# Writing q and k halves with 8 transfers per batch instead of 24, rows of maxima queued ahead of the stacks, residual loads issued sooner

## The chip, the cores and the metric

One core of a Trainium2 chip runs the whole program in one launch. The metric is the device time of one execution in microseconds (us), and the time of a kernel is the median over its runs. TensorE is called PE (its weight loads PEld), VectorE DVE, ScalarE ACT, GpSimd POOL and SyncE SP. SP does nothing here but wait and issue DMAs.

## The reference

Sixteen batches of 512 tokens with 256 channels go through an attention block with 16 heads of 16 channels, and the result (8192 tokens) through a mixture of experts, top 2 of 8. All is float32.

```python
qkv = jnp.einsum('bsh,oh->bso', xn, W_qkv) + b_qkv
qkv = qkv.reshape(B, S, 3, NH, HD).transpose(2, 0, 3, 1, 4)
q, k, v = (qkv[0], qkv[1], qkv[2])
scores = jnp.einsum('bhqd,bhkd->bhqk', q, k) / jnp.sqrt(jnp.asarray(HD, x.dtype))
probs = jax.nn.softmax(scores, axis=-1)
ctx = jnp.einsum('bhqk,bhkd->bhqd', probs, v)
ctx = ctx.transpose(0, 2, 1, 3).reshape(B, S, H)
out = jnp.einsum('bsh,oh->bso', ctx, W_out) + b_out
...
x = x + _layernorm(_L0_attn_ref(_layernorm(x, axis=-1), L0_attn_ln_gamma, L0_attn_ln_beta, L0_attn_W_qkv, L0_attn_b_qkv, L0_attn_W_out, L0_attn_b_out), axis=-1)
x = x + _layernorm(_L0_ffn_ref(_layernorm(x, axis=-1), L0_ffn_router_kernel_DE, L0_ffn_kernel_gating_EDF, L0_ffn_kernel_up_EDF, L0_ffn_kernel_down_EFD), axis=-1)
```

## The kernel before

The program has four parts: `prepare_weights`, `attention` (all batches, the first two thirds of the time), `experts` and `finish`. The change is inside `attention`.

Attention works on a batch in 16 steps `s` (here s0 to s15). The 16 heads are four groups `g` of four heads. In each step PE makes four products `sm` (L722, scores whose row maxima DVE takes into `mx`), four products `stp` (L730, transposed scores with the maxima subtracted, which ACT turns into `probs`), and four products `cacc` (L700, context). The `stp` of step s belongs to batch b, group s//4. The `sm` runs two groups ahead: at s0 group 2 and at s4 group 3 of batch b, at s8 group 0 and at s12 group 1 of batch b+1. Between them stand small uses of PE from the table `USES`, among them `("mt", g)`, the transpose of the maxima of group g (L657): `mt` 1 in s0, 2 in s4, 3 in s8, 0 in s12. PE takes all of this in the written order, so one product that waits stops the rest.

Each of q and k is held as a high and a low half (`qk_hi`, `qk_lo`), and the score product contracts over 48 rows: three copies of the 16 channels (for q: hi, hi, lo; for k: hi, lo, hi). These 48 rows are the "stacks" `q_st` and `k_st`, with one slot per group, which PE reads. As they need another layout than the projection gives, they go through DRAM:

- `write_qk(i, c, k)` writes the halves of two groups (c = 0: groups 0 and 1; c = 1: groups 2 and 3), for q (k = 0) and k (k = 1), to `qk_d`: six transfers of 64 partitions x 2 KB.
- `stack(i, g, old)` waits until all writes of its c have landed, then loads group g with four transfers of 48 rows x 4 KB: q and k, each for the partitions from 0 (`a` = 0) and from 64 (`a` = 1). The slot must have been read by the last `stp` of the batch before.
- `max_rows(i, g, n)` brings the maxima into two more rows of `q_st`: once DVE has copied the transpose `mt` out, it writes `mt_d` (L443), waits for that to land, and issues two transfers of 2 rows x 4 KB (L446).

PE waits for all four loads of a group before the first `sm` of that group (`stack_in`), and for its maxima before the first `stp` of it (`m_in`). All these transfers are issued by SP, one after the other, in the order of `body(b)`; a wait there holds back everything behind it. GpSimd has its own list of work per batch: it loads x (`xa`), stores the normalised output for the experts (`xn2_d`, in the trace `xn_d`), loads the residuals `xp` and `yp`, and does small arithmetic in between.

Of the kernel before, what the change touches and what calls it, by code (L numbers as in the profile page):

```python
# [5 lines left out]
F32 = mybir.dt.float32  # L6
# [7 lines left out]
P = 128  # L14
NH = 16
HD = 16
EPS = 1e-5
G = 4
HG = NH // G
VW = 32  # L20
KR = 3 * HD
KM = KR + 2
HALF = 64
# [234 lines left out]
SPREAD = ("stats1", "stats3", "lna")  # L258
CONTEXT_AT = 1
STACK = 4 * 16  # L260
WRITES = 12 * 16
LOADED = (2 * 9 + 4) * 16

TURN = {"pe": (3, 3, 3), "act": (1, 1, 1), "dve": (1, 2, 3)}
# [10 lines left out]
def attention(nc, W, R, x, y_d, x2_d, xn2_d, table_d, sum_d, qk_d, mt_d, wm_d, router, w_src, w_max, cleared):  # L275
# [5 lines left out]
    B = x.shape[0]  # L281
    with ExitStack() as ctx:
# [9 lines left out]
        z, z_hi, z_lo, qk_hi, qk_lo, probs = (W[n] for n in ("z", "z_hi", "z_lo", "qk_hi", "qk_lo", "probs"))  # L292
# [9 lines left out]
        a = sb("a", [P, 4, 256])  # L302
# [54 lines left out]
        qk_w = [sem(f"qk_w{c}") for c in range(2)]  # L357
# [19 lines left out]
        def wait(eng, s, value):  # L377
            if not (isinstance(value, int) and value <= 0):
                eng.wait_ge(s, value)

        def there(b, lag):
            return not isinstance(b, int) or 0 <= b + lag < B
# [29 lines left out]
        with nc.Block() as block:  # L412
            @block.sync
            def _(sp):
                sp.dma_start(wr[:], router.rearrange("(c p) e -> p c e", p=P)).then_inc(wr_in, 16)

                def write_qk(i, c, k):

                    wait(sp, free["qk"], 4 * i + 2 * c + k + 1)
                    carry(sp, sp_passed)  # L420
                    if k == 0:
                        wait(sp, stack_in[2 * c], STACK * i)
                        wait(sp, stack_in[2 * c + 1], STACK * i)
                    for r, src in enumerate((qk_hi, qk_lo, qk_hi) if k else (qk_hi, qk_hi, qk_lo)):
                        for a in range(2):
                            sp.dma_start(qk_d[k, c, a, r], src[a * HALF:(a + 1) * HALF, 2 * c + k, :].bitcast(F32)).then_inc(qk_w[c], 16)

                def stack(i, g, old):

                    c = g // 2  # L430
                    wait(sp, qk_w[c], WRITES * (i + 1))
                    carry(sp, sp_passed)
                    wait(sp, st_full, old)
                    for k, st_ in enumerate((q_st, k_st)):
                        for a in range(2):
                            src = qk_d[k, c, a].rearrange("r (d s) n -> (r d) (s n)", s=4)[:, g % 2 * 1024:(g % 2 + 1) * 1024]
                            sp.dma_start(st_[a * HALF:a * HALF + KR, g, :, :].rearrange("p s n -> p (s n)").bitcast(F32), src).then_inc(stack_in[g], 16)

                def max_rows(i, g, n):

                    wait(sp, free["mt"], n + 1)
                    wait(sp, m_in[(g - 1) % 4], 32 * (i + (g > 0)))
                    sp.dma_start(mt_d.rearrange("r (k n) -> k r n", n=P), mt[:, g % 2, :, :].bitcast(F32)).then_inc(mt_w, 16)  # L443
                    wait(sp, mt_w, 16 * (n + 1))
                    for a in range(2):
                        sp.dma_start(q_st[a * HALF + KR:a * HALF + KM, g, :, :].rearrange("p s n -> p (s n)").bitcast(F32),  # L446
                                     mt_d[:, a * 1024:(a + 1) * 1024]).then_inc(m_in[g], 16)

                def load_part(n):

                    e, k = parts[n]
                    if n == 0:
                        sp.wait_ge(w_red, 12)
                    if n >= RB:
                        sp.wait_ge(part_lo, n - RB + 1)
                    sp.dma_start(raw[:, n % RB, :].rearrange("p (c f) -> p c f", c=2 if k < 2 else 4), w_src[k][e]).then_inc(part_in[n % RB], 16)

                def body(b):
                    n = 4 * b
                    if isinstance(b, int) and b == 3:  # L460

                        sp.wait_ge(wm_ready, 2)
                        sp.dma_start(wm_d.rearrange("(p k) -> p k", k=3), wm[:]).then_inc(wm_out, 16)
                        sp.wait_ge(wm_out, 16)
                        sp.dma_start(wm_all[:], wm_d.unsqueeze(0).to_broadcast([P, 3 * P])).then_inc(wm_in, 16)
                    if isinstance(b, int) and b == B - 1:
                        for part in range(RB):
                            load_part(part)
                    if there(b, 0):
                        max_rows(b, 1, n + 1)  # L470
                        stack(b, 3, 64 * b)
                    if there(b, 1):
                        write_qk(b + 1, 0, 0)
                        write_qk(b + 1, 0, 1)
                        stack(b + 1, 0, 16 * (n + 1))
                    if there(b, 0):
                        max_rows(b, 2, n + 2)
                    if there(b, 1):
                        stack(b + 1, 1, 16 * (n + 2))
                    if there(b, 0):  # L480
                        max_rows(b, 3, n + 3)
                    if there(b, 1):
                        write_qk(b + 1, 1, 0)
                        write_qk(b + 1, 1, 1)
                        stack(b + 1, 2, 16 * (n + 3))
                        max_rows(b + 1, 0, n + 4)
                    if there(b, 0):
                        zero_rows = W["zeros"][:].bitcast(F32).unsqueeze(1).to_broadcast([P, 4, 256])
                        sp.dma_start(sum_d[bass.ts(b, 512), :].rearrange("(t p) h -> p t h", p=P), zero_rows).then_inc(sum_zero, 16)
                iterations(sp, body)  # L490
                for part in range(RB, len(parts)):
                    load_part(part)
                sp.wait_ge(sum_zero, 16 * B)

            @block.gpsimd
            def _(pool):
# [8 lines left out]
                def rows(dram, i):  # L505
                    return dram[bass.ts(i, 512), :].rearrange("(t p) h -> p t h", p=P)
# [38 lines left out]
                def residual(i):  # L545

                    wait(pool, x2_done, i)
                    carry(pool, pool_passed)
                    pool.dma_start(xp[:], rows(x.rearrange("b s h -> (b s) h"), i)).then_inc(xp_in, 16)
                    wait(pool, free["out"], 2 * i)  # L550
                    wait(pool, y_out, 16 * (i + 1))
                    carry(pool, pool_passed)
                    pool.dma_start(yp[:], rows(y_d, i)).then_inc(yp_in, 16)
                    wait(pool, yp_in, 16 * (i + 1))
                    nc.gpsimd.tensor_tensor(yp[:], yp[:], W["bo"][:].unsqueeze(1).to_broadcast([P, 4, 256]), ALU.add).then_inc(yp_done, 1)

                def body(b):
                    if there(b, 2) and not (isinstance(b, int) and b == -2):
                        i = b + 2
                        wait(pool, y_done, 4 * i)  # L560
                        carry(pool, pool_passed)
                        pool.dma_start(xa[:], rows(x.rearrange("b s h -> (b s) h"), i)).then_inc(x_in, 16)
                    if there(b, -2):
                        i = b - 2
                        wait(pool, xn_lo, i + 1)
                        carry(pool, pool_passed)
                        pool.dma_start(rows(xn2_d, i), xn_s[:].rearrange("p t a h -> p t (a h)")).then_inc(xn2_out, 16)
                    if there(b, -1) and not (isinstance(b, int) and b == B):
                        residual(b - 1)
                    if there(b, 2):  # L570
                        i = b + 2

# [8 lines left out]
                    if there(b, -1):  # L581
                        i = b - 1
# [3 lines left out]
                    if there(b, -1):  # L586
                        i = b - 1
# [10 lines left out]
                    if there(b, 2):  # L598
                        i = b + 2
# [2 lines left out]
                        pool.dma_start(rows(y_d, i), y[:]).then_inc(y_out, 16)  # L602
                    if isinstance(b, int) and b == B - 1:
                        residual(b)
                    if there(b, -3):
                        enter(b - 3)
                nc.gpsimd.iota(iota_i[:, 0:E], pattern=[[RT, E]], base=1 - TE, channel_multiplier=0).then_inc(list_const, 1)
# [131 lines left out]
            def _(act):  # L739
                sc = nc.scalar  # L740

                def extra(b, kind, i, lag):
# [9 lines left out]
                    elif kind == "qk":  # L752
                        wait(act, qk_w[i // 2], WRITES * d)
                        sc.activation(qk_hi[:, i, :], bank[:], ACT.Identity,
# [725 lines left out]
def build(nc, x, gamma, beta, w_qkv, b_qkv, w_out, b_out, router, w_gate, w_up, w_down, out):  # L1480
    B, S, H = x.shape
# [3 lines left out]
    def dram(name, shape, dt=F32):  # L1485
        return nc.dram_tensor(name, shape, dt).ap()
# [1 line left out]
    y_d, x2_d = dram("y_d", [T, H]), dram("x2_d", [T, H])  # L1488
    xn2_d = dram("xn2_d", [T + P, 2 * H], F16)
    sum_d = dram("sum_d", [T + DUMP, H])  # L1490
    qk_d, mt_d = dram("qk_d", [2, 2, 2, KR // HD, HALF, S]), dram("mt_d", [2, HG * S])
    table_d = dram("table_d", [E * RT, 4], I32)

    wm_d = dram("wm_d", [3 * P])
# [55 lines left out]
```

## Time and profile before

| | |
|---|---|
| time, median of 3 runs | 2109.0 us (2106.87 to 2117.04) |
| time of the profiled execution | 2119.62 us |
| its span | 2118.1 us, 40516 instructions |
| PE, DVE, ACT, POOL busy | 82%, 64%, 49%, 41% of the span |
| granted TensorE clock, mean | 0.876 of full |
| DMA queue 1 (SP), 0 (GpSimd) | 154.81 MB and 87.33 MB, 30.8% and 19.6% of 16 DMA engines |

Busy time is the union of an engine's instructions. Times inside the trace are counted from the start of the span. In a row of a timeline the first number is the start, the second the duration, and brackets at the end give the idle time before it and what ended it.

### The profile page before, as it was taken

How to read it: one execution, taken by the hardware profiler on the slowest of the kernel's cores; microseconds unless marked ns; L12 is line 12 of the kernel's file. 1: busy time of each engine (PE TensorE's matmuls, PEld its weight loads, DVE VectorE, ACT ScalarE, POOL GpSimd, SP SyncE). 2: the span in 40 equal slices, each digit the busy share in tenths (PEclk: the TensorE clock that was granted, in tenths of full speed). 3: DMA queues.
4: the chain of work that ended last, by engine and by line, in shares of the span. 5: the costliest groups of instructions: out<-in, count | busy, mean ns of one | idle time of the engine just before them, and what ended most of it. 6: DMA issues, size and time to landing. Idle time of an engine off the chain costs nothing. (4 is left out here: it accounts for less than half of the span.)

```text
span 2118.1 us, 40516 instructions
## 1 busy us (share of the span) xinstructions
PE 1729.3 (82%) x11404; PEld 1072.8 (51%) x11404; DVE 1349.8 (64%) x2818; ACT 1043.0 (49%) x1877; POOL 874.7 (41%) x1104
## 2 busy tenths in 40 slices
PE   2578888889989889899888888712999999999940
PEld 1233344444444444444444444412888888888840
DVE  5566877877878888887888878561333333333338
ACT  1145556556566566566556556630434444444425
POOL 3001111243244234233333323474566666666648
PEclk9578788998899899898999899755999999999975
DMA  5545554564554545545446445442588776666648
GB/s 158 133 116 163 166 153 106 127 156 102 135 145 115 142 126 124 141 116 135 131 116 157 109 107 152 121 149 41 88 169 166 121 103 101 104 100 100 103 86 271
DMA packets 247660, 273.13 MB, mean 129 GB/s; under 512 B 121904, under 2 KB 185392, under 8 KB 247408
## 3 DMA queue, kind: packets, MB, share of 16 engines
q1 hardware_dynamic: 177024, 154.81, 30.8%
q0 software_dynamic: 45040, 87.33, 19.6%
q10 hardware_dynamic: 25472, 29.36, 4.3%
q8 instruction: 75, 1.23, 0.3%
q14 instruction: 49, 0.40, 0.1%
HBM read 138.91 MB, written 113.87 MB: 119 GB/s over the span
## 5 line engine op out<-in xcount | busy, mean ns | idle before, releaser
L832 ACT ACTIVATE probs<-stp 128x512 f32<-128x512 f32 x1024 | 572.3, 598 | 534.9 <-PE stp L730 529.7
L1052 DVE TENSOR_REDUCE a_mx<-sm 128x1 f32<-128x512 f32 x1024 | 681.5, 683 | 230.1 <-PE sm L722 228.2
L722 PE MATMUL sm<-k_st,q_st 48*128 48x512 f32 x1024 | 476.8, 520 | 121.1 <-DVE a_mx L1052 83.5
L730 PE MATMUL stp<-q_st,k_st 50*128 50x512 f32 x1024 | 466.1, 523 | 32.9 <-DMA q_st<-mt_d 30.4
L722 PEld LDWEIGHTS sm<-k_st,q_st 48*128 48x128 f32 x1024 | 191.0, 207 | 493.9 <-DVE a_mx L1052 292.0
L700 PE MATMUL cacc<-probs,v_aug 128*32 128x512 f32 x2048 | 317.8, 697 | 1.3 <-ACT probs L832 1.2
L1348 DVE SCALAR_TENSOR_TENSOR e_h<-ps_u,u_scale,e_sg 128x512 f32<-128x512 f32 x142 | 106.6, 751 | 321.4 <-PE ps_u L1268 321.4
L1238 POOL DMA_INDIRECT sum_d<-e_yw,e_pair x142 | 226.4, 1595 | 173.4 <-ACT e_yw L1322 143.0
L730 PEld LDWEIGHTS stp<-q_st,k_st 50*128 50x128 f32 x1024 | 185.9, 207 | 51.7 <-issue 20.0
L1266 PE MATMUL ps_g<-e_x_t,we_hi 128*128 128x256 f16 x568 | 155.6, 274 | 48.4 <-DMA e_x_t<-e_xg 48.3
L1311 ACT ACTIVATE e_sg<-ps_g,g_scale 128x512 f32<-128x512 f32 x142 | 97.5, 687 | 191.4 <-PE ps_g L1268 184.1
L500 POOL TENSOR_SCALAR a_rs<-a_st 128x4 f32<-128x4 f32 x48 | 11.9, 247 | 432.5 <-DVE a_st L849 431.2
L1227 POOL DMA_INDIRECT e_xg<-xn_d,e_pair x142 | 142.4, 1003 | 53.4 <-issue 43.0
L1268 PE MATMUL ps_g<-e_x_t,we_lo 128*128 128x256 f16 x568 | 155.5, 274 | 0.0
L1266 PE MATMUL ps_u<-e_x_t,we_hi 128*128 128x256 f16 x568 | 155.5, 274 | 0.0
L1267 PE MATMUL ps_u<-e_x_t,we_hi 128*128 128x256 f16 x568 | 155.5, 274 | 0.0
L1267 PE MATMUL ps_g<-e_x_t,we_hi 128*128 128x256 f16 x568 | 155.5, 274 | 0.0
L1268 PE MATMUL ps_u<-e_x_t,we_lo 128*128 128x256 f16 x568 | 155.4, 274 | 0.0
L1279 PE MATMUL ps_y<-we_hi,e_h_t 128*128 x568 | 154.9, 273 | 0.7 <-DVE e_h_t L1353 0.7
L1280 PE MATMUL ps_y<-we_hi,e_h_t 128*128 x568 | 154.9, 273 | 0.0
L1281 PE MATMUL ps_y<-we_lo,e_h_t 128*128 x568 | 154.9, 273 | 0.0
L542 POOL DMA_INDIRECT table_d<-pay,a_row_i x128 | 130.9, 1023 | 47.9 <-issue 33.5
(199 smaller groups left out, 2984.3 us busy)
## 6 DMA issues: line engine op xcount, KB each, us to landing
qk_d<-qk_hi SPq DMA_DIRECT2D x256, 128.0 KB, 2.4
q_st<-qk_d SPq DMA_DIRECT2D x128, 192.0 KB, 3.5
k_st<-qk_d SPq DMA_DIRECT2D x128, 192.0 KB, 4.4
qk_d<-qk_lo SPq DMA_DIRECT2D x128, 128.0 KB, 3.9
y_d<-a_y POOLq DMA_DIRECT2D x16, 512.0 KB, 4.7
a_xp<-in_L_attn_hidden_states POOLq DMA_DIRECT2D x16, 512.0 KB, 8.1
a_yp<-y_d POOLq DMA_DIRECT2D x16, 512.0 KB, 9.1
sum_d<-zeros SPq DMA_DIRECT2D x16, 512.0 KB, 4.0
```

The lines of the kernel that those rows point to most:

```text
L700: last = te.matmul(cacc[32 * h:32 * h + 32, :], v_aug[:, jq, HG * gq + h, :], probs[:, jq % 2, h, :], start=(jq == 0), stop=(jq == 3), ski ...
L722: te.matmul(sm[r % 2][:], q_st[at:at + KR, ga, slot, t * P:(t + 1) * P], k_st[at:at + KR, ga, slot, :], start=True, stop=True).then_inc(sm ...
L730: te.matmul(stp[r % 2][:], k_st[at:at + KM, g, r // 2, j * P:(j + 1) * P], q_st[at:at + KM, g, r // 2, :], start=True, stop=True).then_inc ...
L832: sc.activation(probs[:, j % 2, r, :], stp[r % 2][:], ACT.Exp, scale=HD ** -0.5).then_inc(exp_done, 1)
L1052: ve.reduce_max(mx[:, ga % 2, row:row + 1], sm[r % 2][:], AX_X).then_inc(max_done[r % 2], 1)
L1238: pool.indirect_dma_start(sum_d, bass.IndirectOffsetOnAxis(ap=pair[:, k, s, 2:3], axis=0), yw[:, k % 4, s, :], None, compute_op=ALU.add).t ...
L1266: te.matmul(out, weight("hi", e, at, P), x_hi, start=(c == 0), stop=False)
L1267: te.matmul(out, weight("hi", e, at, P), x_lo, start=False, stop=False)
L1268: last = te.matmul(out, weight("lo", e, at, P), x_hi, start=False, stop=(c == 1))
L1279: te.matmul(out, hh_, weight("hi", e, at, 256), start=(c == 0), stop=False)
L1280: te.matmul(out, hl_, weight("hi", e, at, 256), start=False, stop=False)
L1281: last = te.matmul(out, hh_, weight("lo", e, at, 256), start=False, stop=(c == 3))
```

## The change

It has four parts.

1. `qk_d` becomes [k, c, copy, 128, 512] instead of [k, c, a, copy, 64, 512]. `write_qk` issues two transfers of 128 partitions: one writes the half that stands twice to both of its places (2 x 2 KB per partition), one the other half. The bytes are the same.
2. `stack` loads the same 48 rows x 4 KB. But the 64 rows of the other `a` now lie between the copies in DRAM, so that the source has three pieces of 16 rows where it was one run of 48 equal steps.
3. On SP, `max_rows(b, 2)` comes ahead of `stack(b+1, 0)`, and `max_rows(b+1, 0)` ahead of `stack(b+1, 2)`.
4. On GpSimd the loads of `xp` and `yp` are issued before the wait for `xn_lo` and the store of `xn2_d`; the addition of `bo` to `yp` keeps its place behind them.

```diff
-WRITES = 12 * 16
+WRITES = 4 * 16
...
-                    for r, src in enumerate((qk_hi, qk_lo, qk_hi) if k else (qk_hi, qk_hi, qk_lo)):
-                        for a in range(2):
-                            sp.dma_start(qk_d[k, c, a, r], src[a * HALF:(a + 1) * HALF, 2 * c + k, :].bitcast(F32)).then_inc(qk_w[c], 16)
+                    rows_of = qk_d[k, c].rearrange("r p n -> p r n")
+                    twice = rows_of[:, 0:3:2, :] if k else rows_of[:, 0:2, :]
+                    once = rows_of[:, 1, :] if k else rows_of[:, 2, :]
+                    sp.dma_start(twice, qk_hi[:, 2 * c + k, :].bitcast(F32).unsqueeze(1).to_broadcast([P, 2, 512])).then_inc(qk_w[c], 16)
+                    sp.dma_start(once, qk_lo[:, 2 * c + k, :].bitcast(F32)).then_inc(qk_w[c], 16)
...
-                            src = qk_d[k, c, a].rearrange("r (d s) n -> (r d) (s n)", s=4)[:, g % 2 * 1024:(g % 2 + 1) * 1024]
+                            src = qk_d[k, c, :, a * HALF:(a + 1) * HALF].rearrange("r (d s) n -> r d (s n)", s=4)[:, :, g % 2 * 1024:(g % 2 + 1) * 1024]
...
-                        stack(b + 1, 0, 16 * (n + 1))
                     if there(b, 0):
                         max_rows(b, 2, n + 2)
                     if there(b, 1):
+                        stack(b + 1, 0, 16 * (n + 1))
                         stack(b + 1, 1, 16 * (n + 2))
...
+                        max_rows(b + 1, 0, n + 4)
                         stack(b + 1, 2, 16 * (n + 3))
-                        max_rows(b + 1, 0, n + 4)
...
+                    ahead_of_drain = isinstance(b, int) and b == B
+                    if there(b, -1) and not ahead_of_drain:
+                        residual(b - 1)
                     if there(b, -2):
                         i = b - 2
                         wait(pool, xn_lo, i + 1)
...
-                    if there(b, -1) and not (isinstance(b, int) and b == B):
-                        residual(b - 1)
+                    if there(b, -1) and not ahead_of_drain:
+                        residual_sum(b - 1)
...
-    qk_d, mt_d = dram("qk_d", [2, 2, 2, KR // HD, HALF, S]), dram("mt_d", [2, HG * S])
+    qk_d, mt_d = dram("qk_d", [2, 2, KR // HD, P, S]), dram("mt_d", [2, HG * S])
```

SP, from the writes of groups 0 and 1 of the next batch (between s3 and s8) to the maxima of group 3. A row is a line, what is written and from what, the shape, and how often in a row. Before:

```order
L426 DMA qk_d<-qk_hi 64x512 x4
L426 DMA qk_d<-qk_lo 64x512 x2
L426 DMA qk_d<-qk_hi 64x512 x2
L426 DMA qk_d<-qk_lo 64x512 x2
L426 DMA qk_d<-qk_hi 64x512 x2
L437 DMA q_st<-qk_d 48x1024 x2
L437 DMA k_st<-qk_d 48x1024 x2
L443 DMA mt_d<-a_mt 16x2x128
L446 DMA q_st<-mt_d 2x1024 x2
L437 DMA q_st<-qk_d 48x1024 x2
L437 DMA k_st<-qk_d 48x1024 x2
L443 DMA mt_d<-a_mt 16x2x128
```

The same place of the changed kernel:

```order
L427 DMA qk_d<-qk_hi 128x2x512
L428 DMA qk_d<-qk_lo 128x512
L427 DMA qk_d<-qk_hi 128x2x512
L428 DMA qk_d<-qk_lo 128x512
L445 DMA mt_d<-a_mt 16x2x128
L448 DMA q_st<-mt_d 2x1024 x2
L439 DMA q_st<-qk_d 48x1x1024 x2
L439 DMA k_st<-qk_d 48x1x1024 x2
L439 DMA q_st<-qk_d 48x1x1024 x2
L439 DMA k_st<-qk_d 48x1x1024 x2
L445 DMA mt_d<-a_mt 16x2x128
L448 DMA q_st<-mt_d 2x1024 x2
```

Twelve writes became four, the maxima of group 2 (the first `mt_d` here) moved ahead of the stack of group 0, and the two stacks now stand back to back. The loads' shape has become 48x1x1024: source and destination no longer share one count of 48 rows.

SP, the second half of the batch (s10 to the next s0), before:

```order
L426 DMA qk_d<-qk_hi 64x512 x4
L426 DMA qk_d<-qk_lo 64x512 x2
L426 DMA qk_d<-qk_hi 64x512 x2
L426 DMA qk_d<-qk_lo 64x512 x2
L426 DMA qk_d<-qk_hi 64x512 x2
L437 DMA q_st<-qk_d 48x1024 x2
L437 DMA k_st<-qk_d 48x1024 x2
L443 DMA mt_d<-a_mt 16x2x128
L446 DMA q_st<-mt_d 2x1024 x2
L489 DMA sum_d<-zeros 128x4x256
```

And after:

```order
L427 DMA qk_d<-qk_hi 128x2x512
L428 DMA qk_d<-qk_lo 128x512
L427 DMA qk_d<-qk_hi 128x2x512
L428 DMA qk_d<-qk_lo 128x512
L445 DMA mt_d<-a_mt 16x2x128
L448 DMA q_st<-mt_d 2x1024 x2
L439 DMA q_st<-qk_d 48x1x1024 x2
L439 DMA k_st<-qk_d 48x1x1024 x2
L491 DMA sum_d<-zeros 128x4x256
```

The stack of group 2 moved behind the maxima of group 0.

GpSimd, at the start of a batch, before:

```order
L562 DMA xa<-in_L0_attn_hidden_states 128x4x256
L567 DMA xn2_d<-a_xn_s 128x4x512
L549 DMA a_xp<-in_L0_attn_hidden_states 128x4x256
L553 DMA a_yp<-y_d 128x4x256
L555 TENSOR_TENSOR a_yp<-a_yp,bo 128x1024
```

And after:

```order
L567 DMA xa<-in_L0_attn_hidden_states 128x4x256
L551 DMA a_xp<-in_L0_attn_hidden_states 128x4x256
L555 DMA a_yp<-y_d 128x4x256
L575 DMA xn2_d<-a_xn_s 128x4x512
L560 TENSOR_TENSOR a_yp<-a_yp,bo 128x1024
```

The three loads now follow one another without the wait for `xn_lo` between them.

## Rows read from the trace of the kernel before

**Rows 1.** The page, section 1: busy us (share of the span) and instructions

```profile
PE 1729.3 (82%) x11404; PEld 1072.8 (51%) x11404; DVE 1349.8 (64%) x2818; ACT 1043.0 (49%) x1877; POOL 874.7 (41%) x1104
```

**Rows 2.** Windows view: window, length, busy by engine, PEclk, DMA share, GB/s

```profile
270.00:1310.00 1040.00, 925.16 (x5197) 451.79 (x5193) 846.79 (x1941) 617.36 (x1176) 333.34 (x552) 0.90 0.50 129
```

**Rows 3.** Waits from 270 to 1310 us: who, for whom, total us, times, longest

```profile
PEld sm L722 <- DVE a_mx L1052: 228.6, 326, 2.6
...
PE stp L730 <- DMA q_st<-mt_d: 20.4, 14, 1.7
...
PE sm L722 <- DMA k_st<-qk_d: 9.1, 13, 2.0
```

**Rows 4.** Timeline of PE, first products of s4, s8, s12, s0 and transposes of maxima

```profile
903.36 0.28 PE L657 MATMUL misc<-ident,a_mx 128*16 128x128 f32 x1
...
919.25 0.49 PE L722 MATMUL sm<-k_st,q_st 48*128 48x512 f32 x1
...
922.41 0.28 PE L657 MATMUL misc<-ident,a_mx 128*16 128x128 f32 x1
...
938.45 0.50 PE L722 MATMUL sm<-k_st,q_st 48*128 48x512 f32 x1 [0.23 <-DMA k_st<-qk_d]
940.53 0.60 PE L730 MATMUL stp<-q_st,k_st 50*128 50x512 f32 x2 [1.58 <-DMA q_st<-mt_d]
...
958.05 0.49 PE L722 MATMUL sm<-k_st,q_st 48*128 48x512 f32 x1
...
960.84 0.28 PE L657 MATMUL misc<-ident,a_mx 128*16 128x128 f32 x1
...
979.77 0.49 PE L722 MATMUL sm<-k_st,q_st 48*128 48x512 f32 x1 [0.50 <-DVE a_mx L1052]
```

**Rows 5.** Timeline of SP over the same batch (issue times)

```profile
907.98 0.33 SPq L443 DMA_DIRECT2D mt_d<-a_mt  x1
...
910.34 0.77 SPq L437 DMA_DIRECT2D q_st<-qk_d  x2
...
917.98 2.41 SPq L426 DMA_DIRECT2D qk_d<-qk_hi  x4
...
922.90 1.34 SPq L426 DMA_DIRECT2D qk_d<-qk_hi  x2
...
932.58 0.77 SPq L437 DMA_DIRECT2D q_st<-qk_d  x2
...
934.46 0.32 SPq L443 DMA_DIRECT2D mt_d<-a_mt  x1
938.60 0.53 SPq L446 DMA_DIRECT2D q_st<-mt_d  x2
939.25 0.77 SPq L437 DMA_DIRECT2D q_st<-qk_d  x2
...
966.89 0.78 SPq L437 DMA_DIRECT2D q_st<-qk_d  x2
```

**Rows 6.** DMA view, 932.5 to 938.5 us: packets, MB, share; KB, us to landing

```profile
q1 hardware_dynamic: 304, 0.80, 57.4%
...
k_st<-qk_d SPq DMA_DIRECT2D x2, 192.0 KB, 4.4
```

**Rows 7.** DMA view, 928 to 932.5 us in 40 slices: busy tenths, GB/s

```profile
DMA  9989989999999999976535424223122100000000
GB/s 382 364 346 364 455 310 437 401 455 401 382 401 401 401 419 401 382 273 255 219 146 200 164 91 164 109 91 128 73 91 91 55 18 36 18 18 0 0 0 0
```

**Rows 8.** Timeline of GpSimd over the same batch

```profile
910.69 0.82 POOL L562 DMA_DIRECT2D xa<-in_L_attn_hidden_states  x1
920.25 0.79 POOL L567 DMA_DIRECT2D xn_d<-a_xn_s  x1 [8.74 <-DVE a_xn_s L931]
921.03 0.75 POOL L549 DMA_DIRECT2D a_xp<-in_L_attn_hidden_states  x1
...
971.90 0.84 POOL L597 DMA_DIRECT2D x_d<-a_x  x1 [0.74 <-POOL a_rs L502]
```

More of the change, by code:

```diff
@@ L553, in residual, with residual_sum @@
                     pool.dma_start(yp[:], rows(y_d, i)).then_inc(yp_in, 16)
+                def residual_sum(i):
                     wait(pool, yp_in, 16 * (i + 1))
@@ L604, in body @@
                         residual(b)
+                        residual_sum(b)
                     if there(b, -3):
```

## The prediction

> **What bounds the kernel now.** I read the busy times first: PE is busy 82% of the span, DVE 64% [rows 1]. In the attention loop from 270 to 1310 us, 13 batches of about 79 us, PE is busy 925 of 1040 us, at a mean granted clock of 0.90, and the 16 DMA engines 0.50 of the time [rows 2]. Then the waits: PE's largest is for DVE's maxima, many short ones; those for DMAs are small, 20.4 us for the maxima rows and 9.1 us for the stacks [rows 3]. So attention goes at PE's pace, and transfers cost only where they land late.
>
> How near that is, one batch shows. PE first uses a new stack at s4 (919.25), s8 (938.45), s12 (958.05) and the next s0 (979.77) [rows 4]. SP issued the stacks for them at 910.34, 932.58, 939.25 and 966.89 [rows 5]: 8.9, 5.9, 18.8 and 12.9 us ahead. The one for s8 just misses: PE idles 0.23 us for `k_st` and then 1.58 us for the maxima rows [rows 4]. Call these 1.8 us the present loss per batch. The others cause no wait in this batch.
>
> **The writes (part 1).** The bytes stay, the issues fall from 24 to 8. Before, the first six of a c took 917.98 to about 921.7 and the second six start at 922.90, when DVE's low half allows it [rows 5]. Four issues of at most 0.6 us (2.41/4, the same row) then end by 924.1 instead of 927.2. By itself this helps the stack for s8, since that waited for the writes to land (932.58). A wide form could cost more than 0.6 us to issue, up to 1.2 us as the sum of two; there is room for it behind 922.90, so I take nothing either way.
>
> **The maxima rows ahead (part 3).** SP can write `mt_d` about 4.3 us after PE's transpose: 903.36 + 0.28 to 907.98 [rows 4, 5]. For group 2 that is 922.41 + 0.28 + 4.34 = 927.0, for group 0 960.84 + 4.6 = 965.5. From there to the issue of the stack behind it are 2.4 us when DMA is quiet (907.98 to 910.34) and 4.8 us when it is busy (934.46 to 939.25) [rows 5]. So the stack for s8 is issued at 929.4 to 931.8, I take 930.6: two microseconds sooner than now. The maxima rows, issued 0.65 us ahead of it, come in time, and the 1.58 us goes. The stack for s0 is issued at 967.8 to 970.3, I take 969.0: two later than now.
>
> **The loads of the stacks (part 2).** This carries the forecast. Four loads move 768 KB. Now the last lands 5.9 us after the first issue (932.58 to 938.45), while the 16 engines are busy 57.4% of 6 us, 3.4 us each [rows 4, 5, 6]; 2.4 us are start and completion. The changed load has no common row count on its two sides: three pieces of 16 rows against 48 partitions. No row of before shows such a load, so its cost is bounded. Lower end: it is spread as before, 5.9 us. Upper end: its pieces go to three engines. Then each moves 256 KB for a group. At the rate of a well filled stretch, 401 GB/s over 16 engines at nine tenths or more busy [rows 7], 25 GB/s each, that is 10.4 us, with the 2.4 us 12.8 us. At the rate of the stack loads themselves, 0.80 MB in 16 x 3.4 us [rows 6], 14.5 GB/s, it is 18.1 + 2.4 = 20.5 us. I take 12.8 us: a transfer is cut along its outermost dimension, which is now three, and three engines alone should run at the uncrowded rate.
>
> The Trainium skill, DMA: Bandwidth & Descriptors, section "Why a DMA increments its semaphore by 16 and not by 1", says that a transfer runs on the largest number of engines up to 16 that divides the slowest dimensions of both its sides; that gives three for 3 against 48, and the sum below. The same page's "Rules for kernel authors" recommends one 128-partition transfer over two halves, which would make the change a gain; the landing of the loads decides between the two, and no run here shows it yet.
>
> Against need, with 12.8 us:
>
> - s4: issued 910.34, needed 919.25, late by 3.9 us. In the same stretch `xa` is loaded at 910.69, and part 4 adds the two residual loads, which now are issued at 921.03 behind a wait of 8.74 us [rows 8]. Each is 512 KB, 32 KB per engine, 1.3 us at 25 GB/s. All three share the three engines: +3.9. Late 7.8 us (3.9 to 7.8).
> - s8: 930.6 + 12.8 = 943.4, needed 938.45: late 4.9 us (3.7 to 6.2). If s4 slips, so do its transpose and this issue.
> - s12: issued when the `stp` of s7 is done, queued on the engines behind the stack for s8: 10.4 us of data and about 1 us after s8, needed 19.6 us after s8. Nothing. The maxima of group 3 pass the same three engines behind it, with some 5 us to spare.
> - s0: 969.0 + 12.8, plus two GpSimd stores from 971.90 on, 2.6 us, is 984.4, needed 979.77: late 4.6 us (0.8 to 5.9).
>
> Sum 17.3 us per batch. What is behind a late `sm` on PE is everything: `stp`, context and all transposes, and with them DVE and ACT. Subtract the present loss of 1.8 us. Something is also given back: at a mean clock of 0.90, between 1.2 and 2.4 GHz, a fifth of the time is at the low level [rows 2], 16 us per batch, in which the work could take up to 8 us less if pauses let it run at the high one. I take 3.5 us (0 to 8), the pauses being a fifth of the period. Net 12 us per batch, times 16 batches 192 us.
>
> **The residual loads (part 4)** by themselves: GpSimd's addition starts sooner, but none of the waits on PE is for it, so nothing; its price is in s4. If s4 had slack of 4 us it would be free.
>
> The profiled execution took 2119.6 us, 10.6 above the median of 2109.0; I add the 192 to the median: about 2300 us. The ends: 3.9 + 3.7 + 0.8 - 1.8 = 6.6 with 3.1 given back, 3.5 us x 16 = 56, 2165 us; and 15.5 without anything given back plus 4 us for a slightly slower rate, 19.5 x 16 = 312, 2420 us.
>
> **The rivals.**
>
> - *Spread over 16 engines all the same.* Then 5.9 us from 930.6 lands at 936.5, ahead of s8, and 1.8 us per batch are won, 29 us: 2080 us. The s4 stack, now without a wait, meets 1 MB more: 2 x 1.3 us on all engines, which turns the gain to a loss when its slack is below 0.8 us (919.25 shows none that one could name). So 2080 to 2122 us. For it: the bytes and the 4 KB runs are unchanged. Against it: the two sides' row counts. This is the case on the other side; it decides whether a load lands within 7.8 us.
> - *The three engines become the bound by themselves.* At 129 GB/s a batch of 79 us moves 10.2 MB [rows 2], of which 3.1 MB are stacks. The rest is 0.44 MB per engine, and three engines get 1.05 MB of stacks each. At 129/(16 x 0.50) = 16.1 GB/s that is 27.5 + 65 = 93 us, and no stack can start before its slot is read, so gaps come on top: some 100 us, 21 x 16 = 336, 2445 us. At 25 GB/s the stacks take 42 us, 69.5 in all, under the period. For it: 14.5 GB/s of [rows 6]. Against it: that rate was measured with all engines on the same DRAM at once.
> - *Three engines, but the lateness is paid back*, by the clock and by DVE, for which PE waits 229 us in 1040 [rows 3]: 6.6 us per batch against 8. Then 2109 us. Needs all the low bounds together.
>
> **Chances.** Three engines at a good rate, the forecast, 0.72; engines as the bound 0.10; 16 engines 0.14, of it 0.10 faster, 0.03 the same, 0.01 slower; paid back 0.04, half of it within the bound. About 0.5%, 10 us, is what a measurement of this kernel tells from no change. Faster 0.10, same 0.05, slower 0.85. The range holds the forecast's own 2165 to 2420, and reaches to 2130 and 2450 for the neighbouring cases: 0.81.
>
> **What would show it.** In the profile after: the loads of the stacks land 12 to 17 us after the first issue instead of 6; PE's waits for `k_st` or `q_st` from `qk_d`, 9 us in the loop now, grow to 150 us or more, at s4, s8 and s0 and not at s12; PE's wait for the maxima rows vanishes; the batch takes about 91 us; the granted clock rises above 0.90; the DMA share falls while the bytes stay. If the stacks land in under 8 us, part 2 is harmless and the first rival holds. If they land in over 18 us, the second. If the wait at s4 alone is large, the residual loads are the cause.

## The result and the profile after

The changed kernel takes 2428.4 us (median of 4 runs, 2427.7 to 2428.7) beside 2107.9 us for the kernel before, 4 runs each: a ratio of 1.1485, with a 95% interval of 1.1448 to 1.1521. It is slower by 320 us. The forecast was slower, 2300 us, within 2130 to 2450. (Of the six executions of the kernel with the old order in runs 5 to 8, one fell in a slower state and is left out of its median and ratio.)

First the page of the changed kernel: the busy times, the granted clock in 40 slices, SP's queue, and the issues of the stack loads.

```profile
PE 1786.9 (74%) x11404; PEld 1094.7 (45%) x11404; DVE 1337.4 (55%) x2818; ACT 1042.6 (43%) x1877; POOL 876.3 (36%) x1104
...
PEclk9577777787788888878888788887589999999985
...
q1 hardware_dynamic: 169600, 154.78, 21.0%
...
q_st<-qk_d SPq DMA_DIRECT2D x128, 192.0 KB
k_st<-qk_d SPq DMA_DIRECT2D x128, 192.0 KB
```

Against [rows 1], PE is busy 57.6 us longer with the same 11404 products, DVE and ACT are not. Queue 1 moved the same bytes in a smaller share of the 16 engines (21.0%, it was 30.8% of a shorter span). The loads of the stacks have no time to landing any more on the page, so I read it from the wait that each ends.

The loop, in the windows view; it answers to [rows 2]. Columns: window, length, busy us of PE, PEld, DVE, ACT and POOL, clock, DMA share, GB/s.

```profile
270.00:1600.00 1330.00, 1013.83 (x5319) 489.02 (x5319) 859.83 (x1996) 632.79 (x1206) 340.38 (x560) 0.81 0.31 106
```

PE does about as many instructions in 1330 us as before in 1040. The clock fell from 0.90 to 0.81 and the DMA share from 0.50 to 0.31.

PE's waits over the whole span, in us, times and longest. Before:

```profile
PE sm L722 <- DVE a_mx L1052: 83.5, 142, 1.7
...
PE sm L722 <- DMA k_st<-qk_d: 33.7, 18, 18.5
PE stp L730 <- DMA q_st<-mt_d: 30.4, 18, 5.4
```

And after, where the wait for the maxima rows is gone:

```profile
PE sm L731 <- DMA k_st<-qk_d: 345.1, 48, 24.5
...
PE sm L731 <- DVE a_mx L1061: 50.7, 99, 1.4
```

48 waits are three in each of 16 batches; the longest, 24.5 us, is the first of the program, and before had one of 18.5 us there. The account of the span, 2427.2 - 2118.1 = 309.1 us: k_st +311.4, maxima rows -30.4, PE busy +57.6, DVE's maxima -32.8, together +305.8.

One batch on PE, the first products of s4, s8, s12, s0 and the next s4; it answers to [rows 4]:

```profile
1133.58 0.79 PE L731 MATMUL sm<-k_st,q_st 48*128 48x512 f32 x1 [4.67 <-DMA k_st<-qk_d]
...
1157.17 0.79 PE L731 MATMUL sm<-k_st,q_st 48*128 48x512 f32 x1 [5.26 <-DMA k_st<-qk_d]
...
1175.40 0.49 PE L731 MATMUL sm<-k_st,q_st 48*128 48x512 f32 x1
...
1202.54 0.79 PE L731 MATMUL sm<-k_st,q_st 48*128 48x512 f32 x1 [7.17 <-DMA k_st<-qk_d]
...
1229.39 0.79 PE L731 MATMUL sm<-k_st,q_st 48*128 48x512 f32 x1 [4.95 <-DMA k_st<-qk_d]
```

And the issues of the stacks for s4, s8, s12 and s0 on SP, which answer to [rows 5]:

```profile
1119.84 1.49 SPq L439 DMA_DIRECT2D q_st<-qk_d  x2
...
1143.64 1.48 SPq L439 DMA_DIRECT2D q_st<-qk_d  x2
...
1150.33 1.40 SPq L439 DMA_DIRECT2D q_st<-qk_d  x2
...
1185.06 1.47 SPq L439 DMA_DIRECT2D q_st<-qk_d  x2
```

From issue to use are 13.7 us at s4, 13.5 at s8 and 17.5 at s0, all three with PE idle at the end; it was 5.9 us at s8 before. At s12 there are 25.1 us and no wait. Two loads now take 1.5 us to issue instead of 0.8. After each pause the first product takes 0.79 us, at the low clock level; the one at s12, without a pause, 0.49.

How many engines work on the stack for s8, from the DMA view of 1144 to 1158 us (tenths of 16 engines in 40 slices), and from that of 1146 to 1157 us, when its data is under way and no other queue is busy (packets, MB and share):

```profile
DMA  0002022121121111112111111211221122212122
```

```profile
q1 hardware_dynamic: 209, 0.81, 18.8%
```

A share of 18.8% is 3.0 engines out of 16, flat over the stretch, where the loads of before had 57.4% [rows 6]. 0.81 MB in 11 us over three engines is 24.5 GB/s each.

### The profile page after: what moved, and what is told of

The parts are those of the page before. It is cut to its first block and busy times, and to the rows that moved or that the text cites. A ratio compares the mean times of both kernels' runs of the same rounds, so it can differ in the third digit from the quotient of the medians.

```text
span 2427.2 us, 40250 instructions
## 1 busy us (share of the span) xinstructions
PE 1786.9 (74%) x11404; PEld 1094.7 (45%) x11404; DVE 1337.4 (55%) x2818; ACT 1042.6 (43%) x1877; POOL 876.3 (36%) x1104
## 3 DMA queue, kind: packets, MB, share of 16 engines
q0 software_dynamic: 45040, 87.33, 16.9%
## 5 line engine op out<-in xcount | busy, mean ns | idle before, releaser
L731 PE MATMUL sm<-k_st,q_st 48*128 48x512 f32 x1024 | 508.0, 557 | 400.8 <-DMA k_st<-qk_d 345.1
L731 PEld LDWEIGHTS sm<-k_st,q_st 48*128 48x128 f32 x1024 | 207.5, 226 | 796.0 <-issue 326.5
L739 PE MATMUL stp<-q_st,k_st 50*128 50x512 f32 x1024 | 489.9, 550 | 2.2 <-ACT probs L841 2.1
L709 PE MATMUL cacc<-probs,v_aug 128*32 128x512 f32 x2048 | 343.9, 750 | 1.3 <-ACT probs L841 1.2
L739 PEld LDWEIGHTS stp<-q_st,k_st 50*128 50x128 f32 x1024 | 194.2, 222 | 13.6 <-ACT probs L841 11.6
## 6 DMA issues: line engine op xcount, KB each, us to landing
y_d<-a_y POOLq DMA_DIRECT2D x16, 512.0 KB, 10.8
```

The lines of the kernel that those rows point to most:

```text
L709: last = te.matmul(cacc[32 * h:32 * h + 32, :], v_aug[:, jq, HG * gq + h, :], probs[:, jq % 2, h, :], start=(jq == 0), stop=(jq == 3), ski ...
L731: te.matmul(sm[r % 2][:], q_st[at:at + KR, ga, slot, t * P:(t + 1) * P], k_st[at:at + KR, ga, slot, :], start=True, stop=True).then_inc(sm ...
L739: te.matmul(stp[r % 2][:], k_st[at:at + KM, g, r // 2, j * P:(j + 1) * P], q_st[at:at + KM, g, r // 2, :], start=True, stop=True).then_inc ...
```

## The experiments

Twelve kernels ran, in four groups; in each a ratio is against runs of the kernel before on the same chip. They change how a stack is laid out, how it is loaded or when transfers are issued, never what is computed, except for the order in which 48 products are added.

**1. The changed kernel with 16 entries outermost.** The contraction does not care about the order of its 48 rows if q and k agree, so one word moves:

```diff
-src = qk_d[k, c, :, a * HALF:(a + 1) * HALF].rearrange("r (d s) n -> r d (s n)", s=4)[...]
+src = qk_d[k, c, :, a * HALF:(a + 1) * HALF].rearrange("r (d s) n -> d r (s n)", s=4)[...]
```

> The changed kernel with one edit: the 48 rows of a stack are loaded in the order (channel, copy) instead of (copy, channel), for q and k alike, so that the source's outermost dimension has 16 entries instead of 3. Writes, order on SP and residual loads stay as changed. Theory (the three-piece form of the loads confines each to three DMA engines and costs the time by their late landing): the last load lands about 6 us after the first issue instead of 13.5 to 17, PE's waits for k_st fall from 345 us in all to under 60, the batch takes 77 to 79 us again, the time is 2080 to 2115 us. Rival A (the new writes, the new order or the residual loads carry part of the loss): the landing improves, but the time stays above 2150 us. Rival B (the loads are late because of their DRAM layout, rows 256 KB apart, whatever the engines): landing and time stay near 2428 us.

Measured: 2085.0 us, ratio 0.9839 (0.9777 to 0.9901). The page gives a landing again, PE's wait is down, and the s4 stack is the tight one:

```profile
k_st<-qk_d SPq DMA_DIRECT2D x128, 192.0 KB, 4.5
```

```profile
PE sm L731 <- DMA k_st<-qk_d: 49.9, 15, 18.4
```

```profile
890.83 0.50 PE L731 MATMUL sm<-k_st,q_st 48*128 48x512 f32 x1 [2.17 <-DMA k_st<-qk_d]
```

The stack for s8 of this run, from 901 to 906 us (packets, MB and share of 16 engines):

```profile
q1 hardware_dynamic: 256, 0.79, 71.2%
```

That is 11 engines' worth for the same load, which three can't give. The same bytes from the same addresses, in the same writes, order and residual loads: putting 16 entries outermost in place of 3 takes away the whole loss of 320 us and more. It also walks the rows in another order, but each of the three engines had run at 24.5 GB/s, as good as the 25 of [rows 7], so their number was the limit and not their pace. Rivals A and B of this run fall. The form with three dimensions is not the cause either: it is kept here.

**2. The kernel before with three pieces.**

```diff
-    qk_d, mt_d = dram("qk_d", [2, 2, 2, KR // HD, HALF, S]), ...
+    qk_d, mt_d = dram("qk_d", [2, 2, 2, KR // HD, HALF + 4, S]), ...
...
-src = qk_d[k, c, a].rearrange("r (d s) n -> (r d) (s n)", s=4)[...]
+src = qk_d[k, c, a, :, 0:HALF].rearrange("r (d s) n -> r d (s n)", s=4)[...]
```

> The kernel before with one edit: the copies in qk_d stand 68 rows apart instead of 64, so that a stack load's source is three pieces of 16 rows; the 24 writes, the order on SP and the residual loads are those of before. Theory: loads land 13 to 17 us after the first issue. The stack for s8 is issued later than in the changed kernel (after the landing of 12 writes), and the maxima rows of group 2 are written behind it through the same engines, so s8 is late by 8 to 11 us, s4 by 4 to 6, s0 by 1 to 4: 15 to 20 us per batch, 2350 to 2450 us, near the changed kernel or above. Rival (the number of transfers and the order carry the loss): under 2200 us.

Measured: 2459.1 us, ratio 1.1610 (1.1547 to 1.1672), 9 us above the expected range. The rival, under 2200 us, falls: three pieces alone cost this much, with the 24 writes, the order on SP and the residual loads of before. With the old order on SP one sees the second effect of three engines. SP around the stack for s8:

```profile
1157.71 1.52 SPq L437 DMA_DIRECT2D q_st<-qk_d  x2
1159.28 1.40 SPq L437 DMA_DIRECT2D k_st<-qk_d  x2
1160.86 0.35 SPq L443 DMA_DIRECT2D mt_d<-a_mt  x1
1171.56 0.53 SPq L446 DMA_DIRECT2D q_st<-mt_d  x2
```

and PE:

```profile
1171.40 0.79 PE L722 MATMUL sm<-k_st,q_st 48*128 48x512 f32 x1 [4.60 <-DMA k_st<-qk_d]
1173.48 0.90 PE L730 MATMUL stp<-q_st,k_st 50*128 50x512 f32 x2 [1.29 <-DMA q_st<-mt_d]
```

The write of 16 KB of maxima, behind the stack on the same queue, took 10.7 us to land (1160.86 to 1171.56), where it took 4.1 before [rows 5]. I had expected 8 to 11 us at s8; it was 5.9 in this batch, the two waits together.

**3 and 4. Parts undone in the changed kernel**, with the three pieces kept. In one the residual loads stand behind the store of `xn2_d` again:

```diff
-                    if there(b, -1) and not ahead_of_drain:
-                        residual(b - 1)
                     if there(b, -2):
...
                     if there(b, -1) and not ahead_of_drain:
+                        residual(b - 1)
                         residual_sum(b - 1)
```

> The changed kernel with the residual loads back behind the wait for xn_lo and the store of xn2_d. The prediction charged their early issue 3.9 us per batch at s4. In the trace after they are issued at 1206 us, 9 us ahead of the stack for s4, and that stack lands 13.9 us after issue, so I expect no such charge: 2415 to 2435 us. If the charge is real, 2365 us. If the late issue now collides with the writes of group 0 and 1, up to 2450 us.

Measured: 2425.1 us, ratio 1.1432 (1.1359 to 1.1505), as expected: no charge at s4 in the changed kernel.

In the other SP has the old order:

```diff
+                        stack(b + 1, 0, 16 * (n + 1))
                     if there(b, 0):
                         max_rows(b, 2, n + 2)
                     if there(b, 1):
-                        stack(b + 1, 0, 16 * (n + 1))
...
+                        stack(b + 1, 2, 16 * (n + 3))
                         max_rows(b + 1, 0, n + 4)
-                        stack(b + 1, 2, 16 * (n + 3))
```

> The changed kernel with the old order on SP: each stack ahead of the maxima rows. Theory (three engines serve a stack for 10.4 us, and whatever is written behind it passes through them): the stack for s8 is issued 2 to 5 us sooner, but the write of the maxima rows of group 2 lands only behind it and the rows 2 to 3 us after that, so PE's wait moves from k_st to q_st<-mt_d at s8 and the sum stays or grows: 2400 to 2480 us. Rival (the order makes the stacks late): faster by 2 us per batch or more, 2390 us or less, with the wait for k_st shorter and none for the maxima rows.

Measured: 2418.5 us, ratio 1.1403 (1.1345 to 1.1460). The wait moved as the theory says, part of it from the stacks to the maxima rows; this is all of it, over the whole span:

```profile
PE sm L731 <- DMA k_st<-qk_d: 253.9, 44, 24.8
PE stp L739 <- DMA q_st<-mt_d: 61.2, 31, 3.1
```

345.1 us became 315.1 in two places, and the time is the same within what can be told. With three engines neither order is the better one as far as these runs can tell.

**5 to 8. The parts with 16 engines.** Four kernels side by side, 6 runs each: the one of run 1 again, the same with the residual loads late, with the old order, and with both undone, which leaves the 8 writes alone (and the loads with 16 entries outermost).

> The same program as e1_dr, run again beside the three that follow, which are each one edit away from it: 0.98 to 0.99 of before.

> e1_dr with the residual loads back behind the wait and the store. In e1_dr the stack for s4 lands 8 to 11 us after issue instead of 6 to 8, and PE waits 0.5 to 2.2 us for it in some batches, as xa, xp and yp move 1.5 MB in the same stretch. If that collision costs, this is 5 to 25 us faster than e1_dr; if the prediction's other reading holds (a late load only moves the collision to the writes of groups 0 and 1, which now have slack), it is within 8 us of e1_dr. GpSimd's wait for yp rises by some 8 us per batch, and nobody waits for GpSimd there.

> e1_dr with the old order on SP. In before the wait for the maxima rows at s8 cost 1.6 us per batch behind a stack of 5.9 us. If the new order is what removed it, it returns here: 10 to 30 us slower than e1_dr, with PE waiting 15 to 30 us for q_st<-mt_d. If the fewer writes alone removed it (the stack for s8 is issued sooner, as its writes land sooner), the two are the same within 8 us.

> The 8 writes and the loads in (channel, copy) order alone; the order on SP and the residual loads as in before. If each part of the change is worth something with 16 engines, this lies between before and e1_dr: 2090 to 2115 us. If the writes are all of the gain, it equals e1_dr within 8 us.

| kernel | median us | ratio to before | interval |
|---|---|---|---|
| run 1 again | 2082.3 | 0.9863 | 0.9813 to 0.9913 |
| residual loads late | 2076.6 | 0.9814 | 0.9768 to 0.9861 |
| old order on SP | 2090.5 | 0.9874 | 0.9813 to 0.9935 |
| 8 writes alone | 2089.2 | 0.9890 | 0.9836 to 0.9944 |

All four beat before, and they cannot be told from one another: the intervals overlap. What shows in the waits is small. PE's wait for the maxima rows in the kernel with 8 writes alone is

```profile
PE stp L738 <- DMA q_st<-mt_d: 23.8, 17, 4.8
```

and with the new order on SP alone undone

```profile
PE stp L739 <- DMA q_st<-mt_d: 9.7, 4, 4.6
```

against 30.4 us in before and none in run 1: the new order takes this wait away, as predicted. With that order alone undone, though, less of it came back than the 15 to 30 us expected, and waits of 10 to 24 us are within the spread of these runs. The 8 writes alone gain 1.1%, with an interval from 0.6% to 1.6%, against 1.4% for all parts; by the medians that is most of it, but the intervals overlap and leave the shares open. That the residual loads should be late is the better guess, not shown.

**9. Eight entries outermost.** Each load is cut into two of 24 rows.

```diff
-STACK = 4 * 16
+STACK = 8 * 16
...
+                            for h in range(2):
+                                at = a * HALF + 24 * h
+                                sp.dma_start(st_[at:at + 24, g, :, :]..., src[8 * h:8 * h + 8]).then_inc(stack_in[g], 16)
```

> e1_dr with each load cut into two of 24 rows, with 8 entries in the source's outermost dimension: eight loads per stack instead of four, the same bytes. If the engine count follows that number, each load runs on the same eight engines: 96 KB per engine and group, at 25 GB/s 3.9 us, but eight issues of about 0.6 us are longer than that, so the last lands some 7.5 to 8.5 us after the first issue, against 6.3. The slack at s4 and s8 is 0 to 2 us: 1 to 3 us per batch lost, 2100 to 2135 us. If the number of engines were not what matters but the form of the load (three dimensions, 0.5 us and more to issue), this would be no different from e1_dr but for the issues.

Measured: 2147.3 us, ratio 1.0168 (1.0113 to 1.0223), above the expected 2135. SP at the stack for s4, and PE:

```profile
930.41 3.48 SPq L441 DMA_DIRECT2D q_st<-qk_d  x4
933.94 2.73 SPq L441 DMA_DIRECT2D k_st<-qk_d  x4
```

```profile
942.48 0.49 PE L733 MATMUL sm<-k_st,q_st 48*128 48x512 f32 x1 [3.13 <-DMA k_st<-qk_d]
```

Issuing alone took 6.3 us (930.41 to 936.67), and the stack was there 12.1 us after the first issue. The run doesn't separate eight engines from eight issues; it stays open how many engines would have been enough.

**10 and 11. One group alone in three pieces**, the others as in run 1:

```diff
+                            order = "r d" if g == 1 else "d r"
-src = ....rearrange("r (d s) n -> d r (s n)", s=4)[...]
+src = ....rearrange(f"r (d s) n -> {order} (s n)", s=4)[...]
```

> e1_dr, but the stack of group 1 alone is loaded in three pieces, as in the changed kernel. It is needed 18 us after its issue. Theory: it lands 13 to 17 us after issue and PE waits for nothing: the time of e1_dr, within 15 us (2075 to 2100 us). If three-piece loads cost by themselves, by crowding three engines or by holding SP, a quarter of the loss is here: 2150 us or more.

Measured, group 1: 2073.8 us, ratio 0.9830 (0.9777 to 0.9882), nothing lost. SP, and then PE's first product of s12 and its waits:

```profile
827.87 1.52 SPq L440 DMA_DIRECT2D q_st<-qk_d  x2
...
835.74 0.34 SPq L446 DMA_DIRECT2D mt_d<-a_mt  x1
841.92 0.53 SPq L449 DMA_DIRECT2D q_st<-mt_d  x2
```

```profile
845.86 0.50 PE L732 MATMUL sm<-k_st,q_st 48*128 48x512 f32 x1
```

```profile
PE sm L732 <- DMA k_st<-qk_d: 44.1, 11, 17.0
```

The maxima written behind the stack still took 6.2 us to land (835.74 to 841.92), and the stack was needed 18.0 us after its issue, so a slow load costs nothing here. With `g == 3`, whose stack is needed 9 us after its issue:

> e1_dr, but the stack of group 3 alone in three pieces. It is needed 7 to 9 us after its issue at s4. Theory: it lands 14 us after issue or later, as xa, xp and yp cross it; PE waits 5 to 8 us per batch at s4, 16 times, and the clock falls a little as in the changed kernel: 2085 + 16 x 6.5 = 2190 us, 2165 to 2220. Together with group 1 this shows whether the loss is the sum of single latenesses. If the loss is one of throughput on three engines, it is under 2130 us.

Measured: 2239.2 us, ratio 1.0612 (1.0555 to 1.0669), above the expected range. SP, GpSimd and PE:

```profile
1050.79 1.54 SPq L440 DMA_DIRECT2D q_st<-qk_d  x2
```

```profile
1051.62 0.82 POOL L568 DMA_DIRECT2D xa<-in_L_attn_hidden_states  x1
1052.43 0.81 POOL L552 DMA_DIRECT2D a_xp<-in_L_attn_hidden_states  x1
1053.21 0.78 POOL L556 DMA_DIRECT2D a_yp<-y_d  x1
```

```profile
1072.15 0.78 PE L732 MATMUL sm<-k_st,q_st 48*128 48x512 f32 x1 [12.27 <-DMA k_st<-qk_d]
```

The stack took 21.4 us, of which 12.3 are wait. In the changed kernel it took 13.7 at this place. The three transfers of 512 KB that GpSimd issued beside it are the likely cause of the rest; run 12 tests it.

**12. The same with the residual loads late.**

> e10_g3_three with the residual loads back behind the wait for xn_lo. In e10_g3_three the stack for s4 landed 21 us after issue, 7 us more than any uncrossed three-piece stack (13.3 to 14), while xa, xp and yp were issued beside it, and PE waited 12.2 us per batch there. If the crossing on three engines costs this, it lands after 14 to 17 us here (xa still crosses it), PE waits 5 to 8 us, and the time falls by 16 x 4 to 16 x 7 us: 2130 to 2180 us. If the loads' early issue is harmless as it was in e3_after_res_late, it stays at 2225 to 2250 us.

Measured: 2207.5 us, ratio 1.0451 (1.0406 to 1.0496): between the two expectations. The edit gives back 1.6% of before, 34 us or 2 us per batch, and PE's wait for `k_st` falls from 199.8 to 167.7 us. One batch of it, whose stack was issued at 1034.68, GpSimd and PE:

```profile
1045.46 0.76 POOL L552 DMA_DIRECT2D a_xp<-in_L_attn_hidden_states  x1
```

```profile
1055.88 0.79 PE L731 MATMUL sm<-k_st,q_st 48*128 48x512 f32 x1 [12.13 <-DMA k_st<-qk_d]
```

Here the stack took 21.2 us, as long as in run 11. `xa` still goes out beside it (1036.69), and the residual loads, 10.8 us behind its first issue now, still come before it lands. The edit moves the crossing and doesn't remove it: issuing these loads early costs 34 us here, and what a stack without any crossing would have saved stays open.

## Why the prediction was right, and where it missed

- **The mechanism was right.** Three pieces against 48 partitions ran on three engines: a DMA share of 18.8%, a landing of 13.5 us where 12.8 was predicted (from 25 GB/s; it was 24.5), and 0.984 of before as soon as the outermost count is 16. This agrees with the rule of the Trainium skill, DMA: Bandwidth & Descriptors, "Why a DMA increments its semaphore by 16 and not by 1", that the number of engines is the largest up to 16 that divides the slowest dimensions of both sides: 3 for 3 and 48, 16 for 16 and 48. The same page's advice in "Rules for kernel authors", of one 128-partition transfer in place of two over halves, agrees with run 8, where the 8 writes, which also put two of the three copies into one transfer, are 1.1% faster.
- **The size was short, and the range held by its margin.** 192 us were forecast and 320 measured. 2428.4 us lie beyond the 2165 to 2420 that the forecast worked out for its own case, and inside 2450 only because the range was widened for the neighbouring cases. That much is luck.
- **The places were right.** Waits at s4, s8 and s0 and none at s12, by 4.67, 5.26 and 7.17 us in one batch, 17.1 in all; predicted 7.8, 4.9 and 4.6, in all 17.3. That the sums agree so well is chance: s4 was put 3.1 us too high and s0 2.6 too low. The batch takes 95.8 us (1133.58 to 1229.39), not 91. The wait for the maxima rows vanished (30.4 us).
- **s4 was wrong in its parts.** I put 3.9 us on the residual loads crossing the stack. In the changed kernel they go out before it:

```profile
1187.79 0.84 POOL L605 DMA_DIRECT2D x_d<-a_x  x1 [0.74 <-POOL a_rs L504]
...
1206.17 0.82 POOL L567 DMA_DIRECT2D xa<-in_L_attn_hidden_states  x1
1206.98 0.81 POOL L551 DMA_DIRECT2D a_xp<-in_L_attn_hidden_states  x1
1207.75 0.78 POOL L555 DMA_DIRECT2D a_yp<-y_d  x1
```

  The stack for the next s4 is used at 1229.39 and was issued at 1215.36, after these three had landed (6.1 us or less each). From 1187.79 to 1206.17 GpSimd waits for no other engine, while PE stands still at s0 until 1202.54, so GpSimd comes early against PE and SP in the longer batch. Where s0 has no such pause, in run 11, the loads go out beside the stack. s0 was late by more than predicted (17.5 us from issue to use against 15.4); beside GpSimd's two stores, SP's own store of 512 KB of zeros (`sum_d`) goes out behind that stack at 1188.20, which the prediction left out, and no run separates the three.
- **The term that failed is what is "given back".** I took 3.5 us per batch off, for a clock that rises when PE pauses. It fell, from 0.90 to 0.81, and PE's busy time grew by 57.6/16 = 3.6 us per batch: the term has the wrong sign and costs 7 us. With it at +3.6, and 2.1 us given back on DVE's waits (32.8/16), the sum is 17.3 - 1.8 + 3.6 - 2.1 = 17.0 us per batch. One batch is not the mean of all: with the start included, the waits for stacks are 345.1/16 = 21.6 us instead of 17.3, and the loss of before is (33.7 + 30.4)/16 = 4.0 instead of 1.8. That gives 21.6 - 4.0 + 3.6 - 2.1 = 19.1, against the measured 309.1/16 = 19.3. The sign "the granted clock rises above 0.90" was plainly refuted. Windows of the changed kernel around the pauses at s4 and s8, and the loops of the kernels with hardly a pause and with one long pause per batch (run 1 again, run 11), give the clock as the last but two:

```profile
1133.60:1150.20 16.60, 15.93 (x89) 7.17 (x89) 13.41 (x31) 10.89 (x20) 0.00 (x0) 0.84 0.22 81
...
1157.20:1173.80 16.60, 15.92 (x79) 6.52 (x79) 12.96 (x31) 9.93 (x19) 1.25 (x2) 0.84 0.11 45
```

```profile
270.00:1260.00 990.00, 886.75 (x5148) 441.09 (x5144) 823.13 (x1929) 614.35 (x1167) 331.93 (x550) 0.93 0.47 135
```

```profile
270.00:1400.00 1130.00, 916.71 (x5145) 452.27 (x5141) 818.13 (x1919) 610.87 (x1162) 326.24 (x544) 0.86 0.39 118
```

  Hardly a pause 0.93, one 0.86, three 0.81: a pause is followed by a stretch at 1.2 GHz. The Trainium skill, TensorE: Matmul & The Clock Gate, Part 1, says that the clock is throttled by default and activity releases it; that is the sign I should have used, and the products of 0.79 us behind each pause agree.
- **The second rival had the time, but not the mechanism.** It said 2445 us, by three engines that are busy all the time. They ran at 24.5 GB/s, not 16, so that the four stacks take them some 43 us of a batch of 96. Group 1 alone in three pieces costs nothing, group 3 alone 157 us (2239.2 - 2082.3, from two chips). This fits a loss made of single latenesses; groups 0 and 2 were not run alone, so that the parts add up is not shown.
- **The first and the third rival fell.** 16 engines all the same fell with the share of 18.8%; its number, 2080 us, is what the kernel takes once it has them. That the lateness is paid back fell with the clock, and its other source was read too high: the 229 us of [rows 3] are the wait of PE's weight loads. PE itself waited much less for DVE in the same 1040 us of before, and got 32.8 us back over the whole span:

```profile
PE sm L722 <- DVE a_mx L1052: 65.0, 112, 1.7
```

## What to carry to other kernels

When a DRAM layout changes, compare the outermost counts of both sides of every transfer that reads it: 3 against 48 ran on 3 engines, and reordering rows that are summed anyway to 16 against 48 took the share of the engines from 18.8% to 71.2%, for one word. A slow transfer is priced at each use by how far its landing comes behind the need (18 us of room cost nothing, 9 us of room cost 157/16 = 9.8 us per batch), and what is queued behind it can be late with it (the 16 KB write of run 2). And a pause of PE costs more than its length: what follows runs at the low clock.

## What the runs showed of the hardware beside this

Issuing a load of the three-piece form took 0.7 us on SP, against 0.4 us for 48 equal rows (1.40 and 0.88 for two `k_st` loads); with 16 outermost it was 0.6. A 16 KB write behind a three-engine stack took 10.7 us to land, against 4.1, while the DMA queue of SP took 16.9% of the 16 engines (1159.5 to 1171.5 us of run 2).
